# GpSimd's order in the entry of a fused graph layer and expert network: first fetch ahead of one group's scalars, one group's second-norm scalars ahead of a fetch

### Which function is being tuned?

```python
def _layernorm(x, axis=-1, eps=1e-05):
    m = jnp.mean(x, axis=axis, keepdims=True)
    v = jnp.var(x, axis=axis, keepdims=True)
    return (x - m) / jnp.sqrt(v + eps)
...
        norm = dis[row] * dis[col]
        h = x @ W.T + b
        out = jax.ops.segment_sum(norm[:, None] * h[row], col, num_segments=n)
        return jax.nn.relu(out)
...
    x = x + _L0_gnn_ref(_layernorm(x, axis=-1), edge_index, L0_gnn_W, L0_gnn_b)
    x = x + _L0_ffn_ref(_layernorm(x, axis=-1)[None], ...)[0]
    return x
```

### Which lines change?

In the entry, `fetch(0)` moves from behind `ln1(1)` to directly behind the two clearings and the wait for the table. In the first round of the main loop, `ln2(2)` moves from behind `fetch(4)` to in front of it. The later rounds keep their order.

```diff
                 clear_rows(0)
                 clear_rows(1)
-                ln1(1)
                 pool.wait_ge(table_in, 64 * NS)
                 fetch(0)
+                ln1(1)
                 fetch(1)
                 fetch(2)
                 ln2(0)
...
             def body(g):
                 if g + 3 < G:
                     ln1(g + 3)
+                if g == 0:
+                    ln2(2)
                 if g + 4 < G:
                     fetch(g + 4)
-                if g + 2 < G:
+                if 0 < g < G - 2:
                     ln2(g + 2)
```

### What does the profiler show before the change?

The page is one execution under the profiler, slowest core; times in us unless marked ns, Lnnn a source line. Parts: engine busy times, 40 slices in busy tenths (PEclk is TensorE's granted clock), DMA queues, the critical chain, the costliest instruction groups (busy, mean ns, idle before and its releaser), DMA issues.

```text
span 945.6 us, 12343 instructions
## 1 busy us (share of the span) xinstructions
PE 873.7 (92%) x3936; PEld 712.0 (75%) x3936; DVE 763.6 (81%) x1695; ACT 419.6 (44%) x716; POOL 381.3 (40%) x665
## 2 busy tenths in 40 slices
PE   6466449998999999999999999999999999999998
PEld 6456337877888888887888888888788888888876
DVE  6767968869898897988989889898888988877663
ACT  2373334544445444454444544445444454443431
POOL 8889774444242442424324244242442424110000
PEclk9987869999999999999999999999999999999999
DMA  6865432136453352533525335263352533421302
GB/s 163 181 150 137 143 88 41 33 76 146 84 141 100 95 152 67 142 100 92 151 68 146 107 83 152 64 153 98 90 151 68 149 94 93 104 63 54 88 13 75
DMA packets 74904, 99.22 MB, mean 105 GB/s; under 512 B 44083, under 2 KB 44083, under 8 KB 69840
## 3 DMA queue, kind: packets, MB, share of 16 engines
q1 hardware_dynamic: 49080, 89.01, 36.8%
q0 software_dynamic: 25760, 9.42, 5.0%
HBM read 55.06 MB, written 25.60 MB: 85 GB/s over the span
## 4 chain that ended last, share of the span: by engine, by line
PE 80%; DVE 8%; POOL 5%; issue 3%; DMA 2%; SPq 1%; ACT 0%; POOLq 0%; DVEq 0%
PE ps L1510 27%; PE ps L1548 22%; PE ps L1472 22%; PE ps L1541 4%; PE ps L1567 2%; POOL x_tile L449 1%; SPq L345 1%; PE ps L1400 1%; DMA x_tile<-in_x,node_u 1%; PE ps L1478 1%; PE ps L1556 1%; DVE z_tile L1056 1%; DVE blocks L1068 1%; PE ps L1446 1%; DVE same L878 1%
## 5 line engine op out<-in xcount | busy, mean ns | idle before, releaser
L510 POOL TENSOR_TENSOR sc<-st 125x4 f32<-125x4 f32 x40 | 10.2, 255 | 331.8 <-DVE st L1047 188.0
L1548 PE MATMUL ps<-w_lo,h_hi 128*125 128x512 f32 x320 | 126.3, 395 | 0.0
L1548 PE MATMUL ps<-w_hi,h_hi 128*125 128x512 f32 x320 | 126.0, 394 | 0.0
L1548 PE MATMUL ps<-w_hi,h_lo 128*125 128x512 f32 x320 | 126.0, 394 | 0.0
L1510 PE MATMUL ps<-xT_hi,w_hi 128*128 128x500 f32 x380 | 107.3, 396 | 5.2 <-issue 3.4
L1115 DVE TENSOR_TENSOR x_tile<-ps,x_tile 125x512 f32<-125x512 f32 x80 | 54.3, 682 | 70.7 <-PE ps L1548 68.9
L536 POOL DMA_INDIRECT u_tile<-edge_sums,table_row x76 | 98.6, 1298 | 28.0 <-issue 21.8
L678 ACT ACTIVATE xn_tile<-x_tile,sc 125x512 f32<-125x512 f32 x80 | 58.7, 805 | 113.6 <-POOL sc L563 107.5
L715 ACT ACTIVATE h_hi<-hid 128x500 fp32r<-128x500 f32 x80 | 48.5, 626 | 122.0 <-DVE hid L1120 122.0
L1510 PE MATMUL ps<-xT_hi,w_lo 128*128 128x500 f32 x380 | 102.5, 391 | 0.0
L1510 PE MATMUL ps<-xT_lo,w_hi 128*128 128x500 f32 x380 | 101.2, 387 | 0.0
(11 more groups left out here) (215 smaller groups left out, 1816.0 us busy)
## 6 DMA issues: line engine op xcount, KB each, us to landing
xn_tile<-blocks SPq DMA_DIRECT2D x304, 64.0 KB, 2.0
x_tile<-in_x SPq DMA_DIRECT2D x20, 896.0 KB
z_tile<-blocks SPq DMA_DIRECT2D x272, 64.0 KB
out<-x_tile SPq DMA_DIRECT2D x19, 896.0 KB
edge_sums<-sums SPq DMA_DIRECT2D x4, 672.0 KB
x_tile<-in_x SPq DMA_DIRECT2D x20, 104.0 KB
out<-x_tile SPq DMA_DIRECT2D x19, 104.0 KB
edge_sums<-sums SPq DMA_DIRECT2D x4, 448.0 KB
```

Of the source, the lines that this page charges most:

```text
L510: tt(t[0:P, 0, :], stats[0:P, :, 1], stats[0:P, :, 4], ALU.add).then_inc(done, 1)
L1548: op = t.matmul(ps[0:P, ffn2_bank(g, j), :], lhs[:, m, j * P:(j + 1) * P], rhs[:, m, :], start=False, stop=m == MC - 1 and n == 2)
```

### How fast was the old version?

| | before |
|---|---|
| median of 3 runs | 947.09 us (946.5 to 949.05) |
| the profiled execution's own time | 947.35 us |
| its span in the profile | 945.6 us |
| TensorE busy | 873.7 us (92%) |
| VectorE busy | 763.6 us (81%) |
| ScalarE busy | 419.6 us (44%) |
| GpSimd busy | 381.3 us (40%) |
| TensorE's share of the chain that ended last | 80% |
| GpSimd's share of that chain | 5% |
| mean granted clock of TensorE | 0.973 of full speed |

### What was predicted before the run?

In the entry only the first fetch was taken to hold TensorE back, through VectorE's wait for its rows. The sum was 947.1 - 4.0 - 0 = 943.1 us, with 941.0 to 945.4 us in 8 of 10 cases.

### What happened to the run time?

Run time stayed within half a per cent, down by 0.38%.

With the change the kernel takes 943.83 us (median of 6 runs, 943.27 to 944.54), and the kernel before 947.31 us over the 6 runs beside it (946.5 to 949.05). The ratio is 0.9962 with a 95% interval of 0.9949 to 0.9974, so the change saves 3.5 us, and the interval allows 2.5 to 4.8. The profiled execution of after took 944.22 us with a span of 942.5 us.

The account below looks back on a forecast made before the run.

Parts of the forecast that it names:

- The start of the fetch: Entry, GpSimd: the table moves until about 116.0 us, so the first transfer issues at about 116.2, not 120.23, 4.0 us sooner.
- The passing on to the end: After the entry: adding starts near 124.8 us, TensorE is then busy nearly without a gap, so the shift should reach the end.
- The slack of the second fetch: Entry: the second fetch starts about where it did; its rows have some slack, needed a dozen microseconds behind the first.
- The case that the prediction named as the other side: Entry, group 1: the second fetch, behind the delayed scalars, lands late and takes the whole gain and more, ending at 948 us.
- The second move: First main-loop round: worth nothing, since VectorE's transpose and ScalarE's next task need group 3's moved columns, which come at 211.29 us.
- The sum: Whole kernel: 947.1 us less 4.0 for the first move and 0 for the second, 943.1 us.

### Why was the prediction right?

**The main cause.** The change is faster because GpSimd issues the first fetch as soon as the table has landed, and no longer behind the scalars of group 1. Counted from SyncE's first issue of the table's last part, TensorE's first transpose of the main part comes 15.82 us later instead of 19.83, and 15.82 again with the first move alone: 4.0 us. The kernel with the first move alone took 944.46 us, the whole change 943.83, the kernel before 947.3 to 947.4.

**The start of the fetch** was taken to be bounded by the table, which stopped moving at about 116.0 us, so that 4.0 us and not the full 6.2 us from the end of the clearing would be won. That held: GpSimd idled 2.26 us for the table and issued at 115.87, 4.36 us sooner, of which 0.36 us is an execution that reached the table's writing sooner (109.53 against 109.89). With 1.80 us of clearing taken out of the way as well, the idle time grew to 4.28 us and the fetch came no sooner. That the size came out to within 0.1 us is in part luck. The trace of the kernel before showed movement until 6.1 us behind SyncE's first issue of the table's last part, and 0.2 us were put between that and the fetch; in the trace after, the movement ended 5.7 us behind that issue (115.25) and the fetch followed 0.6 us later. The two misses of 0.4 us cancel.

**The passing on to the end** (TensorE is busy nearly without a gap, so the shift should reach it) held as well. From TensorE's first transpose to group 0's first product, before and after both take 33.96 us. From TensorE's restart behind a later idle time of some 3 us (at 214.05 us before, 210.90 after) to the end, the profiles of all seven kernels looked at agree within 0.5 us (731.1 to 731.6). In between, the profile of after takes 1.2 us more, as the clock fell behind an idle time of 1.82 us there and in that of before it did not. So the spans differ by 3.1 us only: 0.4 from the earlier start of the table's writing and 4.0 from the fetch, less 1.2. In another kernel that runs the schedule of before up to there, the clock fell too. Filling that idle time with matmuls moved neither kernel's median (943.99 and 947.55 us). The 3.1 us of the two spans so are a comparison of two single executions at different clocks. The medians' 3.5 us have an interval (2.5 to 4.8) that holds both 3.1 and 4.0.

**The slack of the second fetch** was said to be some, by its rows being needed a dozen microseconds behind the first ones. Nothing was lost, but that was close, and in part luck, as no size had been put to the slack. In the kernel before, the rows had landed 5.05 us ahead of VectorE's adding of them. After the change they landed at 136.02 us, by the issue of SyncE's loads that wait for them, and VectorE began to add them at 136.09: 0.07 us. The second fetch did not come earlier with the first because the displaced scalars stand between the two. The case that the prediction named as the other side, the second fetch late and the whole gain taken, is real. With the clearing of its tile put between as well, it went out 3.4 us later, VectorE waited 2.33 us for its rows, and the kernel took 947.04 us, which is the time before the change.

**The second move** was taken to be worth nothing, as the moved columns of group 3 arrive when ScalarE's scaling ends. That held as far as the runs can tell: alone it measured 948.2 us with a ratio of 0.9999 (0.999 to 1.0008), ScalarE's wait for GpSimd's scalars (11.82 us) turned into one of 6 us for the columns, and TensorE's idle time was 2.94 us, where it was 3.38 before. But the tie, to within 0.02 us, is that of the kernel before only. With the first move alone the columns came 0.38 us before ScalarE was done scaling, and that kernel's median lies 0.6 us above the whole change's. Its profile lost nothing by it (782.9 us from group 0's first product to the end, against 783.2 with both moves), so whether the second move is worth some tenths next to the first stays open.

**The sum**, 947.1 - 4.0 = 943.1 us, lay 0.7 us under the 943.83 measured. Of that, 0.2 us is its starting value, since the kernel before measured 947.31 beside the change. The other half microsecond, between 4.0 and the 3.5 us of the medians, is within the interval, and no run here assigns it.

### What carries over to other kernels?

When a piece of work is moved out of the way of a wait, ask what the wait ends on next: here the next bound, the table's landing, came 2.26 us behind the clearing and set the gain. What is displaced lands somewhere, so look at the margin of the next consumer and put a number to it: the rows of the second fetch had 5.05 us before and 0.07 us after, and 3.4 us more in front of that fetch took back everything. An engine's long wait (11.8 us, put down to GpSimd) is worth nothing to remove if a second input of its successor comes at the same microsecond.

### What did the runs show of the hardware?

- GpSimd's small operations are stretched by VectorE's work beside them. The first scalar operation of group 1 took 2.27 us in the kernel before, next to VectorE's subtraction of two tiles (2.81 us), and 0.21 us in its new place. The Trainium skill, "SBUF — State Buffer", section "SBUF: two separate sides", has the two share a pair of ports as "an exclusive lock, not a bandwidth split"; the stretched operation begins 0.6 us behind the subtraction (113.96 and 113.36) and ends with it (116.23 and 116.17), which agrees. With the clearing behind the first fetch, four such operations of 0.20 us took 0.58 to 0.71 us each, as they came to lie beside VectorE's adding of the rows.
- TensorE's clock fell from 2.4 to 1.2 GHz (granted clock 1.00 and 0.50) behind an idle time of 1.82 us in three of five profiles that had it (after, and the kernels with one move alone), and did not in two (before, and the kernel with the clearing behind the first fetch). Where it fell, TensorE needed 51.5 to 51.8 us from there to its restart behind its next idle time of some 3 us, and 50.2 to 50.4 us where it did not. The kernel with the second move alone and the kernel before run one schedule up to there, and it fell in the one and not in the other, so two single profiles shouldn't be subtracted without a look at the clock.
- Sixteen transfers issued in a row by SyncE took 10.4 to 11.3 us to issue in the same place of seven kernels, with no relation to either move. TensorE's restart there came 0.1 us behind ScalarE's copying of the first logits, which stands behind ScalarE's copying of the moved columns. In five of the seven kernels ScalarE waited for the last of these transfers to land (0.37 to 6.55 us); in the kernel before its scaling ended with the landing, and with the first move alone 0.38 us behind it.
